# Another order of the steps in two transformer layer passes

**Trace summary.** One profiled execution on the slowest core, in us unless ns is written; L12 is line 12 of the kernel. 1 busy time (PEld: TensorE's weight loads), 2 busy tenths in 40 slices (PEclk: granted clock), 3 DMA queues, 4 the chain that ended last, 5 costly groups with the idle time before them and its releaser, 6 DMA issues. The chain is left out here.

```text
span 4963.6 us, 92256 instructions
## 1 busy us (share of the span) xinstructions
PE 4643.6 (94%) x30217; PEld 2886.3 (58%) x30217; DVE 3710.5 (75%) x8735; ACT 3324.3 (67%) x7034; POOL 2011.9 (41%) x2814
## 2 busy tenths in 40 slices
PE   6999999999999999967999999999769999999998
PEld 2333333333333333325788878888547888788886
DVE  4787878787878788855777777777457887888886
ACT  1677767776777677745767676766447676767674
POOL 4323232323232233214555554545145555555552
PEclk7999999999999999978999999999889999999999
DMA  1000000000000000010000000000110000000000
GB/s 31 10 16 12 16 13 16 12 15 14 15 13 15 13 14 13 15 58 16 17 18 16 18 17 20 15 19 13 41 35 20 23 27 22 26 23 24 23 25 24
DMA packets 115927, 98.54 MB, mean 20 GB/s; under 512 B 20512, under 2 KB 113268, under 8 KB 115444
## 3 DMA queue, kind: packets, MB, share of 16 engines
q1 hardware_dynamic: 105940, 89.24, 6.0%
q10 hardware_dynamic: 9504, 3.16, 0.3%
HBM read 57.22 MB, written 26.21 MB: 17 GB/s over the span
## 5 line engine op out<-in xcount | busy, mean ns | idle before, releaser
L478 DVE TENSOR_REDUCE a_row_max<-a_psum 128x1 f32<-128x1024 f32 x1056 | 1274.3, 1216 | 368.2 <-PE a_psum L362 367.8
L424 ACT ACTIVATE a_probs<-a_psum 128x512 f32<-128x512 f32 x2048 | 1178.7, 600 | 497.8 <-PE a_psum L376 459.7
L376 PE MATMUL a_psum<-a_stacks 98*128 98x512 bf16 x2048 | 775.2, 384 | 62.9 <-issue 17.8
L376 PEld LDWEIGHTS a_psum<-a_stacks 98*128 98x128 bf16 x2048 | 196.9, 96 | 815.8 <-issue 625.3
L362 PE MATMUL a_psum<-a_stacks 96*128 96x512 bf16 x2112 | 647.5, 388 | 9.3 <-DVE a_row_max L478 7.4
L553 POOL COPY a_source<-a_source 128x128 bf16<-128x128 bf16 x544 | 176.4, 351 | 1161.8 <-DVE a_source L463 1161.8
L383 PE MATMUL a_psum<-a_probs,a_v_ones 128*17 128x512 f32 x4096 | 538.2, 598 | 0.0
L1074 ACT ACTIVATE l_probs<-l_probs,l_neg_max 128x256 f32<-128x256 f32 (+1 forms) x1024 | 496.4, 490 | 0.3 <-DVE l_neg_max L1144 0.3
L1067 ACT COPY l_probs_t<-l_psum 128x512 f32<-128x512 f32 (+1 forms) x512 | 284.6, 556 | 287.7 <-PE l_psum L979 282.8
L1144 DVE CUSTOM_DVE_ANT_0 l_probs<-l_psum,l_mask 128x256 f32<-128x256 f32 (+1 forms) x1024 | 355.0, 403 | 162.1 <-PE l_psum L970 160.8
L1254 POOL TENSOR_TENSOR l_work_a<-l_work_a,l_work_b 128x512 f32<-128x512 f32 x256 | 392.7, 1534 | 186.8 <-DVE l_work_a L1134 170.3
(11 more groups left out here) (150 smaller groups left out, 10093.7 us busy)
## 6 DMA issues: line engine op xcount, KB each, us to landing
l_x<-x_scratch SPq DMA_DIRECT2D x128, 128.0 KB, 4.9
a_x_in<-x SPq DMA_DIRECT2D x10, 1024.0 KB, 5.4
x_scratch<-a_x_out SPq DMA_DIRECT2D x72, 128.0 KB, 1.7
a_x_res<-x SPq DMA_DIRECT2D x8, 1024.0 KB, 5.5
x_scratch<-l_x_out SPq DMA_DIRECT2D x64, 128.0 KB, 4.2
l_x_in<-x_scratch SPq DMA_DIRECT2D x64, 128.0 KB, 4.7
out<-l_x_out SPq DMA_DIRECT2D x64, 128.0 KB, 1.7
l_normed<-l_y SPq DMA_DIRECT2D x128, 63.5 KB
```

Of the source, the lines that this page charges most:

```text
L376: pe.matmul(score_banks[s.n % 2], k_rows, q, start=True, stop=True).then_inc(scores_ready, 1)
L424: act.activation(probs[:, s.n % (2 * GRP)], score_banks[s.n % 2], ACT.Exp, scale=float(INV_SCALE)).then_inc(probs_ready, 1)
L478: dve.tensor_reduce(row_max[:, s.j, s.t:s.t + 1], max_banks[s.n % 2], AX.XY, ALU.max, negate=True)\
```

**Starting point.**

- median time of 3 runs: 4960.77 us (4956.39 to 4962.46)
- time of the profiled execution: 4965.39 us
- its span, first to last instruction: 4963.6 us
- TensorE (PE) busy: 4643.6 us, 94%
- VectorE (DVE) busy: 3710.5 us, 75%
- ScalarE (ACT) busy: 3324.3 us, 67%
- GpSimd (POOL) busy: 2011.9 us, 41%
- mean granted TensorE clock: 0.973

**Computes.**

```python
def _layer(x, ...):
    h = shift_token(x)
    q, k, v = jnp.split(h @ wqkv, 3, axis=-1)
    q = l2norm(q) * qs
    k = l2norm(k) * ksc
    q, k = rotary_xpos(q, k)
    o = local_attention(q, k, v)      # softmax over two windows of 128 keys
    x = x + o @ wo
    h = shift_token(x)
    h = (h - mu) / jnp.sqrt(var + 1e-05) * lg + lb
    a, g = jnp.split(h @ w1 + b1, 2, axis=-1)
    h = a * jax.nn.gelu(g, approximate=False)
    return x + h @ w2 + b2
```

**Modification.** Only `plan_layer` changes: the same steps are added in another order within a turn of the loop. The tile that a step works on is different in a few cases: `y_shift` is now `s - 4` near the front (it was `s - 3` at the end), `p_transpose` part 2 is `s - 3` at the front (it was `s - 2` near the end), some `finish`, `finish_mean` and `load_x1` steps have other lags. No engine's code for a step changes. The core of the diff:

```diff
     for s in range(-2, TILES + 14):
         phase = s % MGRP
+        add("p_transpose", s - 3, 2)
         add("ln_apply", s - 5)
...
         add("window_scores", s - 2, 0)
         add("squares", s - 1)
         add("spread", s - 3)
+        add("ln_transpose", s - 5)
+        add("bias", s - 8)
...
         add("exp", s - 2, 0)
-        add("exp", s - 2, 1)
-        add("attend", s - 3, 0)
+        add("y_shift", s - 4)
         if phase == 3:
             add("mlp_out", s - 11)
+        add("attend", s - 3, 0)
+        add("rope_sin", s - 1)
         add("p_transpose", s - 3, 3)
-        add("rope_sin", s - 1)
+        add("exp", s - 2, 1)
+        if phase == 1:
+            add("finish", s - 13)
         add("window_scores", s - 2, 1)
+        add("project_v", s - 2)
+        add("attend", s - 3, 1)
+        add("o_split", s - 3)
...
+        add("rope_cos", s - 1)
+        add("o_rest", s - 3)
+        add("h_transpose", s)
...
+        add("y_stats", s - 4)
+        add("p_transpose", s - 2, 0)
...
-        add("ln_transpose", s - 5)
-        add("load", s + 2)
-        add("bias", s - 8)
-        add("project_v", s - 2)
-        add("attend", s - 3, 1)
+        if phase == 2:
+            add("mlp_in", s - 10, 4)
+        if phase == 0:
+            add("mlp_in", s - 8, 0)
+        if phase == 3:
+            add("mlp_out", s - 10)
...
+        if phase == 1:
+            add("mlp_in", s - 9, 2)
         if phase == 0:
             add("finish", s - 11)
+        add("p_transpose", s - 2, 1)
+        if phase == 3:
+            add("mlp_out", s - 9)
         add("exp", s - 2, 2)
-        add("p_transpose", s - 2, 0)
-        add("o_split", s - 3)
-        add("rope_cos", s - 1)
-        add("o_rest", s - 3)
...
-        if phase == 0:
-            add("mlp_in", s - 8, 0)
...
-        if phase == 2:
-            add("mlp_in", s - 10, 4)
...
-        if phase == 1:
-            add("mlp_in", s - 9, 2)
-        add("p_transpose", s - 2, 1)
-        add("h_transpose", s)
+        add("wo", s - 3)
+        if phase == 2:
+            add("mlp_in", s - 10, 5)
         if phase == 3:
             add("mlp_out", s - 8)
-        add("wo", s - 3)
...
+        if phase == 0:
+            add("mlp_in", s - 8, 1)
         if phase == 1:
             add("mlp_in", s - 9, 3)
-        if phase == 2:
-            add("mlp_in", s - 10, 5)
...
-        if phase == 0:
-            add("mlp_in", s - 8, 1)
-        add("y_stats", s - 4)
         add("turn_q", s - 1)
         add("exp", s - 2, 3)
...
         add("project_k", s)
         add("turn_k", s - 1)
+        add("invert", s - 2)
+        add("load", s + 2)
         add("project_q", s)
...
-        add("p_transpose", s - 2, 2)
...
-        add("invert", s - 2)
-        add("y_shift", s - 3)
     return steps
```

More of the change, by code:

```diff
@@ L632, in plan_layer @@
         phase = s % MGRP
+        add("p_transpose", s - 3, 2)
         add("ln_apply", s - 5)
+        if phase == 0:
+            add("finish_mean", s - 9)
         add("window_scores", s - 2, 0)
@@ L636, in plan_layer @@
         add("spread", s - 3)
+        add("ln_transpose", s - 5)
+        add("bias", s - 8)
+        if phase == 1 and last:
+            add("load_x1", s - 7)
         add("exp", s - 2, 0)
-        add("exp", s - 2, 1)
-        add("attend", s - 3, 0)
+        add("y_shift", s - 4)
         if phase == 3:
             add("mlp_out", s - 11)
+        add("attend", s - 3, 0)
+        add("rope_sin", s - 1)
         add("p_transpose", s - 3, 3)
-        add("rope_sin", s - 1)
+        add("exp", s - 2, 1)
+        if phase == 1:
+            add("finish", s - 13)
         add("window_scores", s - 2, 1)
+        add("project_v", s - 2)
+        add("attend", s - 3, 1)
+        add("o_split", s - 3)
+        if phase == 3 and last:
+            add("load_x1", s - 10)
+        add("rope_cos", s - 1)
+        add("o_rest", s - 3)
+        add("h_transpose", s)
+        if phase == 0:
+            add("finish", s - 10)
+        add("y_stats", s - 4)
+        add("p_transpose", s - 2, 0)
         if phase == 3:
             add("finish_mean", s - 11)
-        add("ln_transpose", s - 5)
-        add("load", s + 2)
-        add("bias", s - 8)
-        add("project_v", s - 2)
-        add("attend", s - 3, 1)
+        if phase == 2:
+            add("mlp_in", s - 10, 4)
+        if phase == 0:
+            add("mlp_in", s - 8, 0)
+        if phase == 3:
+            add("mlp_out", s - 10)
+        if phase == 3 and last:
+            add("load_x1", s - 8)
+        if phase == 1:
+            add("mlp_in", s - 9, 2)
         if phase == 0:
             add("finish", s - 11)
+        add("p_transpose", s - 2, 1)
+        if phase == 3:
+            add("mlp_out", s - 9)
         add("exp", s - 2, 2)
-        add("p_transpose", s - 2, 0)
-        add("o_split", s - 3)
-        add("rope_cos", s - 1)
-        add("o_rest", s - 3)
         if phase == 1 and last:
             add("load_x1", s - 9)
-        if phase == 0:
-            add("mlp_in", s - 8, 0)
-        if phase == 1:
-            add("finish", s - 10)
-        if phase == 3:
-            add("mlp_out", s - 10)
-        if phase == 2:
-            add("mlp_in", s - 10, 4)
         if phase == 3:
@@ L671, in plan_layer @@
         if phase == 3:
-            add("mlp_out", s - 9)
-        if phase == 1:
-            add("mlp_in", s - 9, 2)
-        add("p_transpose", s - 2, 1)
-        add("h_transpose", s)
+            add("finish_mean", s - 9)
+        add("wo", s - 3)
+        if phase == 2:
+            add("mlp_in", s - 10, 5)
         if phase == 3:
             add("mlp_out", s - 8)
-        add("wo", s - 3)
-        if phase == 3 and last:
-            add("load_x1", s - 10)
+        if phase == 0:
+            add("mlp_in", s - 8, 1)
         if phase == 1:
             add("mlp_in", s - 9, 3)
-        if phase == 2:
-            add("mlp_in", s - 10, 5)
         if phase == 0:
-            add("mlp_in", s - 8, 1)
-        add("y_stats", s - 4)
+            add("finish", s - 9)
         add("turn_q", s - 1)
         add("exp", s - 2, 3)
-        if phase == 3 and last:
-            add("load_x1", s - 8)
         add("project_k", s)
         add("turn_k", s - 1)
+        add("invert", s - 2)
+        add("load", s + 2)
         add("project_q", s)
-        if phase == 0 and last:
-            add("load_x1", s - 6)
-        if phase == 0:
-            add("finish", s - 12)
-        add("p_transpose", s - 2, 2)
[L701 to L706, removed]
-        add("invert", s - 2)
-        add("y_shift", s - 3)
     return steps
```

**Predicted.** The prediction took TensorE to bound the layer passes. From 96 mlp pairs at 1.1 us of stall, 106 us, it took off 12 us and forecast 5055 us, range 4980 to 5115.

**Effect.** Change in run time: +2.6%.

| | median us | range | ratio to before, 95% interval |
|---|---|---|---|
| before | 4960.19 | 4956.39 to 4962.46 | 1 |
| after | 5090.08 | 5085.58 to 5091.8 | 1.0261 [1.0243, 1.0279] |

A forecast was written before the change was run, and what follows sets the result against it.

The forecast's parts named there:

- TensorE is the limit, and the other steps that move have slack: Layer passes: TensorE busy 1266.4 of 1300 us in the first; moved loads, bias, means and finishes cost nothing.
- The 12 us taken off for steps at the ends and for vanishing waits: Layer passes: 12 us subtracted from the 106 us loss, as TensorE had idled 34 us in the first pass.
- ScalarE's added work between the gates: Between an mlp pair's two Gelus: two 1.28 us table loads and two 0.51 us activations, together 3.6 us.
- Slack of the turned keys: Between ScalarE's copy of the turned queries and TensorE's turning of the keys: 0.35 us to spare.
- The stall of 1.1 us for each pair: TensorE waits about 1.1 us before turning the keys, in 96 pairs over both layers: 106 us.
- the old place of the exponential: Ahead of the first gate: removing the exponential gives ScalarE 1.0 us, mostly lost again waiting for the scaled output.
- The rival that named a faster kernel, of 4945 us: ScalarE keeps 1.0 us, the 1.1 us stall vanishes, a quarter of TensorE's idle time goes; chance of faster 0.08.

**Why the prediction was right, and by how much it missed.**

The direction and the mechanism were right. The forecast was 5055 us, a loss of 94 us, and the loss was 129.9 us.

**The main cause.** The new order puts one part of the exponentials between the two products of an mlp pair. ScalarE takes the Gelu of those products (the gates) with one table, and the exponentials need another one. So each such pair has two more table loads of 1.28 us. ScalarE had 2.10 us of idle time before the second gate, and the two loads and two activations that now stand there are 3.7 us. So ScalarE is late for the copy that empties the bank of the turned (transposed) queries, and TensorE waits before it turns the keys into the same bank. Its wait for that copy was 1.9 us in all before and is 102.6 us now. To take out these loads alone, a function without a table of its own was put in place of that part of the exponentials, so that the kernel leaves out the softmax of two heads. In the otherwise unchanged new order this took 4965.07 us, against 4962.68 us before. With that one exponential part alone put back to its place behind the value projection it took 4966.87 us. With it alone moved in the old order the kernel took 5083.65 us, 121 of the 130 us. With two more loads for each pair in the old order, and nothing moved, it took 5009.44 us.

**TensorE is the limit, and the other steps that move have slack: nearly right.** With the exponential put back the new order was 4 us slower than the old one, at the edge of what can be told apart. The trace of that run agrees: eight tile steps took 160.36 us where they took 160.02 in the old order, about 5 us in all.

**The 12 us taken off for steps at the ends and for vanishing waits: about right.** The forecast counted 96 pairs. The traces have 44 extra pairs of loads in each pass, 88 in all: in the last turns of a pass all exponentials are done, and four pairs of each pass have none between their products. The eight pairs that are missing are 9 of the 12 us at the forecast's own 1.1 us. TensorE's waits, without the start of the layer and the copy of the queries, added up to 78.6 us before and 72.9 us after. So some waits did shrink, though the largest of them, for the rotated queries, did not (21.2 before and 22.2 us after).

**ScalarE's added work between the gates: a little too small.** Two loads and two activations were put at 3.6 us. In the old order with the exponential moved, it is 3.7 us from the start of the first extra load to the gate (2971.88 to 2975.58), since the accumulator read after an activation and the start of a load add about 0.1 us.

**Slack of the turned keys: 0.30, not 0.35 us.** It was read as the distance from the end of the copy of the queries to the next start on TensorE. A matmul that waits starts 0.05 us after the end of the copy (2984.27 to 2984.32). The usable slack is only what is above that.

**The stall of 1.1 us for each pair: the term that was sized too small.** It measured 1.36 us, from the start of one turn to the next. The next product of TensorE then comes about 0.1 us later still: from the turn of the keys to the next turn of probabilities it is 1.84 us before (2937.51 to 2939.35) and 1.93 after (2984.32 to 2986.25). These two make 1.45 of the 1.49 us by which the tile step with a pair grew. The other 0.04 us is there without the loads too: the new order with the exponential put back has a step of 19.49 us and the old one of 19.45. Another reading of the stall gives the same: the copy of the queries started 0.92 us after the turn of the queries before (2935.67 to 2936.59), and 2.58 us after it now (2981.12 to 2983.70). That is 1.66 us later, less 0.30 us of slack.

**Why the old place of the exponential gave nothing back: right, with a reason that is only half of it.** The forecast said that taking 1.0 us of activations from ahead of the first gate is mostly lost, as the scaled output waits behind the later value projection. In the new order the idle time does stand ahead of the cast of the scaled output: 1.17 us, and 0.18 us with the exponential put back. So all of the 1.0 us is lost. But it doesn't take a later value projection. In the old order, with the value projection where it was, the same move left 1.02 us of idle time ahead of the copy of the turned probabilities. In both orders the activations had filled a time in which ScalarE has to wait for others anyway.

The rival that named a faster kernel, of 4945 us, needed ScalarE to keep that 1.0 us. No run shows it: the two idle times of 1.17 and 1.02 us are what became of it.

The Trainium skill, page "ScalarE: Activation LUTs", section "What ACT_TABLE_LOAD costs", gives 1283 ns for the load and 1380 ns more for a drain, about 2.66 us for a switch. The trace agrees with 1283 ns. It doesn't show the drain as idle time here: a copy that starts at 2977.29 and lasts 0.58 us ends at 2977.87, the load starts at 2977.89, and the exponential starts at 2979.18, 0.01 us after the load's end. From the start of that copy to the start of the exponential it is 1.89 us, and 0.47 us in the kernel without the extra loads (2949.58 to 2950.05), where the two overlap. So a switch delays the next activation by 1.42 us here. By the page's sum two more switches would be 5.3 us and, as an estimate worked out from it, a stall of some 4 us for each pair (5.3 us and 1.1 us of activations, less 2.10 us of idle time and 0.30 us of slack), about 350 us in 88. The measured 129.9 us and the starts in the trace decide against it.

The same page, section "Table sets: the hidden batching unit", tells one to batch activation calls by table set. The runs bear it out, with a limit: two extra loads for each pair, 2.56 us of ScalarE time, cost only 0.48 us for each pair in the old order, because an idle time of 2.10 us took up most of them.

**What to carry to other kernels.**

When steps that share an engine are reordered, list that engine's functions in the new order first: an exponential that lands between two Gelus adds two table loads that stand nowhere in the source. Then compare the added time with the idle time before the next step that another engine waits for, and with the slack of that engine. Only what is above both reaches the end, but it does so for every such pair, 88 times here. Work taken away from ahead of a wait gives nothing back if the engine has to wait there for something else.

**What the runs showed of the hardware.**

- A table load lasts 1283 ns every time in these traces, and neighbours stand within 0.02 us of it. A small activation between two loads, with its gaps, takes 0.25 us.
- A matmul that waits for ScalarE's copy starts 0.05 us after the end of the copy in the trace. The idle time put down for it (1.20 us) is about 0.15 us shorter than the delay of its start (1.36 us), since the modelled ends of pipelined matmuls overlap the next start. So the 102.6 us that the list of waits shows in 86 waits are less than what was lost. With 0.15 us for each, and the 0.1 us by which the next product comes later still, they make about 124 us as an estimate, and the traced executions are 123.7 us apart.
